# Rope factors loaded with x, repeated semaphore waits dropped, the mean matrix made on GpSimd, and 24 idle matmuls first on TensorE in place of 14

## The chip, the cores and the metric

One Trainium2 chip, 8 cores, two dies of four. Each core runs the same program on its own sequence of the batch, and no core talks to another. The metric is the device time of the slowest core, in microseconds (us). The median of three runs of the kernel before is 113.06 us (112.99 to 113.2).

## What is computed

A layer of linear attention with rope and decay, then a pre-norm block with softmax attention and four small experts, on x of shape (8, 512, 128) in float32:

```python
x = x + _L0_attn_ref(_layernorm(x), Wq, Wk, Wv, Wo, gn_weight, gn_bias)
#   q, k rotated by cos, sin; (q k^T / sqrt(8)) * decay, causal; @ v; group norm; @ Wo.T
x = x + _L0_ffn_ref(_layernorm(x), ...)
#   rms norm; q, k normed by head; causal softmax attention; residual;
#   rms norm; gate over 4 experts, top 2; experts of width 256 with gelu or silu; residual
```

16 heads of 8. The first 32 columns of the second attention's and of the experts' output are zero.

## The kernel before, in words

A core has 512 tokens in four tiles of 128, tokens on the partitions. All constants and activations live in SBUF, and the eight PSUM banks of 128x512 are handed out in turn. The order of all work is written out by hand in `TABLE` (L67 to L86), a list of steps with a two- or three-letter name each. Every engine's program walks the same list and takes the steps that it has a part in (`take`, L357; TensorE's loop at L704). So each engine works strictly in table order, and semaphores carry the data from one to the next. A bank is filled by TensorE, read by one other engine, and reused once that one's semaphore says so (`until_read`, L381).

The steps of the opening, in which the change lies:

- `WM n` (L686): n idle matmuls of 128x256 on a tile of zeros, bfloat16. The opening has `WM 14`, and 16 more entries of 4 are strewn over the table from `ST 0` on.
- `XT 0`, `XT 1` (L419): transposes of the two halves of x by TensorE, copied to `xT` by ScalarE.
- `LN 0`, `LN 1` (L887): mean and variance of the rows of x on VectorE, and the power of -1/2 on GpSimd (`lead_root`, L1166).
- `TB 0` to `TB 3`: the rope tables. The factors `decay`, `cos` and `sin` (96 columns) are multiplied out to 512 columns a tile; tiles 0 and 1 by VectorE (L1095), 2 and 3 by GpSimd (L1169). They wait for the load "turns".
- `W1` (L411): the weights of q, k and v times the matrix that takes the mean off, I - 1/C, so that the product is centred. TensorE, then copied over the weights by ScalarE (L731). It waits for the load "first" (192 KB).
- `Q1 t` (L424): the product of tile t with these weights. `RP t` (L898): rope on VectorE, which needs the table and the root. `V1 t`: the values, ScalarE.
- `HI`, `LO`, `QT`, `S1`, `SC`, `ST`, `RO`: q and k split in two parts and transposed, scores, the state between tiles, the output. `ST 0` (L433) is the first product after the four `Q1`; its matmul is a core's first of L438.

The queues. SyncE issues x in two halves, then "second", "third" and "experts" (L1231). ScalarE issues "turns" and then "first" (L839), loads its table and goes on with its steps. VectorE begins with zeros (L1105), then the mean matrix from the identity (L1107), then a memset of 128x2144 (`v1x`, L1108). GpSimd makes the identity with a memset and a select (L1186, L1188), then small constants, masks, `v2x` (L1206), and only then its steps: the root of `LN 0`, `TB 3`, `TB 2`, the root of `LN 1`.

On TensorE the waits of a step stand ahead of its first matmul. Some go through `once` (L371), which drops a wait for a semaphore that was waited for before, whatever the value. The others are issued at every step.

Of the kernel before, what the change touches and what calls it, by code (L numbers as in the profile page):

```python
# [15 lines left out]
CORES = 8  # L16
# [28 lines left out]

LOADS = {
    "first": (("qkv1", 3 * C),),
    "turns": (("decay", 2 * H), ("cos", NT * D), ("sin", NT * D)),
# [19 lines left out]
TB 1, WM 14 0, LN 0, XT 0, TB 0, W1, TB 3, TB 2, LN 1, Q1 0, XT 1, RP 0, V1 0, Q1 1, HI 1 1 0, RP 1, Q1 2, LO 1 1 0, HI 1 0 0  # L68
V1 1, Q1 3, ST 0, LO 1 0 0, HI 1 1 1, LO 1 1 1, WM 4 16, HI 1 0 1, LO 1 0 1, QT 1, S1 1 0, S1 0 0, RP 2, RP 3, S1 0 1, V1 2
S1 1 1, SC 0 0, SC 0 1, HI 1 1 2, WM 4 10, LO 1 1 2, V1 3, WM 4 8, ST 1, WM 4 4, HI 1 0 2, LO 1 0 2, SC 1 0, SC 1 1, RO 0  # L70
S1 0 3, QT 2, N1 0, GV 0, S1 0 2, GR 0, QT 0, S1 1 2, RO 1, CM, W2, GN 0, ON 0, SC 2 0, SC 2 1, S1 1 3, WT 0, WO1 0, X1 0, ST 2
N1 1, SC 3 0, SC 3 1, GV 1, Q2 0, Z 0, HV 0, GR 1, RO 2, HR 0, GN 1, RO 3, ON 1, WM 4 3, WQ 0, RM 0, HI 2 1 0, LO 2 1 0, N1 2
WT 1, WO1 1, HI 2 0 0, WM 4 1, GV 2, LO 2 0 0, GR 2, X1 1, WM 4 12, S2 1 0, S2 0 0, GN 2, Q2 1, HV 1, MX 0 0 0, ON 2, MX 0 0 1
WO1 2, X1 2, WT 2, HR 1, WQ 1, MX 0 1 1, RM 1, Q2 2, Q2 3, WM 4 11, HI 2 0 1, HV 2, WM 4 15, MT 0 0, HI 2 1 1, LO 2 0 1, SH 0 0
WQ 2, LO 2 1 1, HR 2, MX 0 1 0, WM 4 9, WM 4 5, S2 0 1, RM 2, S2 1 1, EX 0 0 0 0, EX 0 0 0 1, HI 2 1 2, WM 4 2, HI 2 0 2
MX 1 0 0, LO 2 1 2, LO 2 0 2, MT 0 1, MX 1 0 1, SH 0 1, MX 1 1 0, WM 4 13, S2 1 2, S2 1 3, S2 0 3, MT 1 0, SH 1 0, MX 1 1 1
S2 0 2, MX 3 0 0 1, EX 0 1 0 1, WM 4 14, Z 1, MT 1 1, MX 3 0 0 0, EX 1 0 0 1, SH 1 1, MX 3 0 1 1, EX 1 0 0 0, WM 4 6, MX 3 0 1 0
EX 1 1 0 1, MX 3 1 1 0, EX 1 1 0 0, WM 4 7, MX 2 0 1 1, MT 3 0, SH 3 0, MX 3 1 0 1, EX 0 1 0 0, PV 1 0 0, MX 3 1 0 0, EX 3 0 0 1
MX 3 1 1 1, EX 3 0 0 0, MX 2 0 0 0, PV 1 1 0, MT 3 1, SH 3 1, OT 1, MX 2 0 0 1, EX 3 0 1 1, MX 2 0 1 0, EX 3 0 1 0, PV 0 0 0
# [125 lines left out]
def build(nc, A):  # L205
# [3 lines left out]
    with ctx:  # L209
# [10 lines left out]
        w, constants = {}, {}  # L220
        for load, parts in LOADS.items():
# [18 lines left out]
        x_in = sb("x_in", [128, NT, C])  # L240
# [125 lines left out]
        def _(pe):  # L366
            P = nc.tensor

            waited = set()

            def once(done, n):  # L371

                if done not in waited:
                    waited.add(done)
                    pe.wait_ge(done, n)

            def until(done, ns):

                pe.wait_ge(S[done], max(ns))

            def until_read(units):  # L381

                last = {}
                for u in units:
                    if u and u[0] == "SC":
                        reader = ("p1_ready", "p1_copied")[u[2] % 2]
                    elif u:
                        reader = READ[u[0]] + (str(u[1] // PT) if u[0] == "PO" else "")
                    if u:
# [21 lines left out]
            def centred(k, source, done):  # L411

                def run():
                    pe.wait_ge(done, 1)
                    once(loaded[source], 16)
                    product((f"W{k}",), [mean[:, k - 1, :]], w[f"qkv{k}"], 3 * C)
                return run

            def xt(h):  # L419
                once(ident_made, 1)  # L420
                pe.wait_ge(x_loaded[h], 16)
                transposed(("XT", h), [x_in[:, t, :] for t in chunk(h, LEAD)])

            def q1(t):  # L424
                once(w1_ready, 1)
                pe.wait_ge(S["xT_ready"], NTH["XT", index(LEAD, t)])
                product(("Q1", t), [xT[:, tile(t)]], w["qkv1"], 3 * C)

            def qt(h):
                pe.wait_ge(S["qk1_ready"], NTH["RP", chunk(h, FIRST)[-1]])  # L430
                transposed(("QT", h), [qk[:, 0, t, :] for t in chunk(h, FIRST)])

            def st(t):  # L433

                pe.wait_ge(S["qk1_ready"], NTH["RP", t])
                pe.wait_ge(S["v1_ready"], NTH["V1", t])
                dst, = fill(("ST", t))
                last = P.matmul(dst[:, 0:C], qk[:, 1, t, :], values(v1x, t, SHIFT), start=True, stop=t == 0, skip_group_check=True)  # L438
                if t:
                    pe.wait_ge(S["state_ready"], t)  # L440
                    last = P.matmul(dst[:, 0:C], ident[:], state[:, t - 1, :], start=False, stop=True, skip_group_check=True)
                last.then_inc(filled, 1)

            def stacked(layer, s, t):

                pe.wait_ge(S[f"low{layer}"], NTH["LO", layer, s, index((FIRST, SECOND)[layer - 1], t)])
                once(ones_set, 1)
# [45 lines left out]
            def n1(h):  # L493

                pe.wait_ge(S["outT_ready"], NTH["RO", chunk(h, MID)[-1]])
                once(loaded["second"], 16)
                product(("N1", h), [cT[:, tile(t)] for t in chunk(h, MID)], w["centre"], C)

            def on(h):
                pe.wait_ge(S["gn_ready"], NTH["GN", h])  # L500
                transposed(("ON", h), [nat[:, t, :] for t in chunk(h, MID)])

            def wo1(h):
                pe.wait_ge(S["onT_ready"], NTH["ON", h])
                product(("WO1", h), [cT[:, tile(t)] for t in chunk(h, MID)], w["o1"], C)

            def wt(h):
# [4 lines left out]
                pe.wait_ge(S["onT_ready"], NTH["ON", h])  # L512
                P.matmul(dst[:, 0:n], w["o1"], cT[:, columns(MID, h)], start=False, stop=True, skip_group_check=True).then_inc(filled, 1)

            def q2(t):
                once(w2_ready, 1)
                pe.wait_ge(S["hT_ready"], NTH["WT", index(MID, t)])
                product(("Q2", t), [xT[:, tile(t)]], w["qkv2"], 3 * C)

            def maxima_begin(t, x, pair, *part):  # L520

                until("copied2", [NTH["S2", 1, k] for k in range(t + 1)] + [NTH["S2", 0, t]])
                once(masks_made, 1)
# [31 lines left out]
            def scores_begin(t, x, kp, pair):  # L555
                pe.wait_ge(shift_ready[t][x], 16)
# [45 lines left out]
            def weigh(t, x, kp):  # L602
# [7 lines left out]
                if x == 0 and kp == 0:  # L610
                    pe.wait_ge(S["v2_ready"], NTH["Q2", t])
                    once(v2_ones, 1)
# [10 lines left out]
            def n2(t):  # L623
                pe.wait_ge(S[f"oT_ready{t // PT}"], NTH["OT", t])
# [18 lines left out]

            def layer(name, weights, sources, ready=("xfT_ready", "XF"), blocks=2):

                def run(c):
                    pe.wait_ge(S[ready[0]], NTH[ready[1], c])
                    once(loaded["experts"], 16)
# [16 lines left out]
            def down_first(t):  # L665

                c = index(CHUNKS, t)
                if t == chunk(c)[0]:
                    for ready, name in (("u0_ready", "U0"), ("h1_ready", "H1"), ("u3_ready", "U3")):
                        pe.wait_ge(S[ready], NTH[name, c])  # L670
# [40 lines left out]
        def _(act):  # L711
# [127 lines left out]
            for name in ("turns", "first"):  # L839
                act.dma_start(constants[name][:], A[name]).then_inc(loaded[name], 16)  # L840
# [18 lines left out]
        def _(dve):  # L859
# [235 lines left out]
            def rope_table(t):  # L1095
# [3 lines left out]
                dve.wait_ge(loaded["turns"], 16)  # L1099
# [6 lines left out]
            dve.wait_ge(ident_made, 1)  # L1106
            V.tensor_scalar(mean[:, 0, :], ident[:], -1.0 / C, None, ALU.add).then_inc(mean_made, 1)  # L1107
# [7 lines left out]
        def _(pool):  # L1115
# [53 lines left out]
            def rope_table(t):  # L1169
# [3 lines left out]
                pool.wait_ge(loaded["turns"], 16)  # L1173
# [41 lines left out]
        def _(sp):  # L1215
            x_v = A["x"].rearrange("p (t c) -> p t c", c=C)
# [14 lines left out]
            for h in range(HALVES):  # L1231
                sp.dma_start(x_in[:, PT * h:PT * h + PT, :], x_v[:, PT * h:PT * h + PT, :]).then_inc(x_loaded[h], 16)
# [53 lines left out]
```

## Time and profile before

| | |
|---|---|
| median of 3 runs | 113.06 us (112.99 to 113.2) |
| the profiled execution, its own time | 113.21 us |
| its span, slowest core (core 7) | 111.4 us |
| spans of the 8 cores | 107.0 to 111.4 us |
| busy: TensorE, VectorE, ScalarE, GpSimd | 94%, 72%, 62%, 38% |
| share of the chain: VectorE, DMA, ScalarE | 10%, 5%, 2% |

The span runs from a core's first instruction to its last; the profiled execution's own time is 1.8 us more. Times in the rows are from the start of the core's span. A page shows the slowest core, and the trace holds all eight. Matmuls overlap: the duration of one is longer than its distance to the next, so groups are compared by their starts. A float32 product of the program stands as two matmuls in the trace.

### The profile page before, as it was taken

How to read it: one execution, taken by the hardware profiler on the slowest of the kernel's cores; microseconds unless marked ns; L12 is line 12 of the kernel's file. 1: busy time of each engine (PE TensorE's matmuls, PEld its weight loads, DVE VectorE, ACT ScalarE, POOL GpSimd, SP SyncE). 2: the span in 40 equal slices, each digit the busy share in tenths (PEclk: the TensorE clock that was granted, in tenths of full speed). 3: DMA queues.
4: the chain of work that ended last, by engine and by line, in shares of the span. 5: the costliest groups of instructions: out<-in, count | busy, mean ns of one | idle time of the engine just before them, and what ended most of it. 6: DMA issues, size and time to landing. Idle time of an engine off the chain costs nothing.

```text
span 111.4 us, 3236 instructions; the slowest of 8 cores (107.0 to 111.4 us)
## 1 busy us (share of the span) xinstructions
PE 104.3 (94%) x1220; PEld 83.0 (74%) x1220; DVE 80.0 (72%) x260; ACT 69.0 (62%) x177; POOL 42.1 (38%) x89
## 2 busy tenths in 40 slices
PE   6639999999999999998999999999999999999991
PEld 4316588979777567776877768788778889999990
DVE  4863779856987999999999987827101555689861
ACT  3211759989969549946794779688996437650020
POOL 6995003504750132320785027657050333090000
PEclk9985599999999999999999999999999999999999
DMA  2999300000000000000000000000000000000011
GB/s 44 181 280 303 129 0 0 9 0 6 3 0 6 0 0 3 1 1 7 4 0 7 0 1 6 1 6 1 6 0 0 3 0 6 0 0 6 0 47 47
DMA packets 1679, 3.11 MB, mean 28 GB/s; under 512 B 320, under 2 KB 1408, under 8 KB 1536
## 3 DMA queue, kind: packets, MB, share of 16 engines
q1 hardware_dynamic: 1376, 2.66, 8.8%
q10 hardware_dynamic: 288, 0.25, 0.9%
q8 instruction: 10, 0.16, 0.6%
q14 instruction: 5, 0.04, 0.1%
HBM read 2.61 MB, written 0.26 MB: 26 GB/s over the span
## 4 chain that ended last, share of the span: by engine, by line
PE 78%; DVE 10%; DMA 5%; ACT 2%; issue 1%; ACTq 0%; DVEq 0%
PE bank L654 16%; PE bank L408 11%; PE bank L618 9%; PE bank L401 8%; PE bank L565 7%; PE bank L661 6%; PE bank L540 6%; PE bank L692 5%; DMA sb_first<-first_dram 5%; DVE mneg L995 3%; PE bank L458 2%; PE bank L528 2%; PE bank L488 2%; DVE p L929 1%; PE bank L553 1%
## 5 line engine op out<-in xcount | busy, mean ns | idle before, releaser
L995 DVE TENSOR_REDUCE mneg<-bank 128x1 f32<-128x512 f32 (+3 forms) x48 | 25.5, 594 | 1.5 <-PE bank L540 1.3
L808 ACT ACTIVATE p<-bank 128x512 f32<-128x512 f32 (+1 forms) x48 | 21.6, 535 | 4.4 <-PE bank L565 4.1
L1137 POOL TENSOR_SCALAR_AFFINE_SELECT p<-p 128x256 f32<-128x256 f32 x32 | 12.5, 411 | 20.9 <-ACT p L808 20.2
L834 ACT ACTIVATE p<-bank 128x256 f32<-128x256 f32 (+2 forms) x21 | 9.0, 434 | 14.3 <-PE bank L654 13.8
L692 PE MATMUL bank<-zeros 128*128 128x256 bf16 x78 | 12.1, 299 | 1.1 <-DVE zeros L1105 1.1
L565 PE MATMUL bank<-q_s,k_s 32*128 32x128 f32 x160 | 11.3, 280 | 0.0
L540 PE MATMUL bank<-k_s,q_s 32*128 32x128 f32 (+3 forms) x64 | 11.3, 389 | 0.0
L618 PE MATMUL bank<-p,v2x 128*32 128x128 f32 x320 | 11.0, 276 | 0.0
L1128 POOL TENSOR_SCALAR_AFFINE_SELECT p<-p 128x512 f32<-128x512 f32 x8 | 4.9, 636 | 14.2 <-ACT p L759 14.2
L565 PEld LDWEIGHTS bank<-q_s,k_s 32*128 32x128 f32 x160 | 9.3, 184 | 1.2 <-issue 0.9
L692 PEld LDWEIGHTS bank<-zeros 128*128 128x128 bf16 x78 | 7.7, 107 | 3.3 <-DVE zeros L1105 1.1
L654 PE MATMUL bank<-p,sb_experts 128*128 128x128 f32 (+1 forms) x60 | 10.2, 314 | 0.0
L654 PE MATMUL bank<-xfT,sb_experts 128*128 128x128 f32 (+1 forms) x54 | 9.5, 316 | 0.0
L618 PEld LDWEIGHTS bank<-p,v2x 128*32 128x32 f32 x320 | 8.1, 109 | 1.4 <-issue 0.9
L654 PEld LDWEIGHTS bank<-p,sb_experts 128*128 128x128 f32 x60 | 8.4, 191 | 0.4
L540 PEld LDWEIGHTS bank<-k_s,q_s 32*128 32x128 f32 x64 | 5.3, 182 | 3.3 <-issue 1.7
L654 PEld LDWEIGHTS bank<-xfT,sb_experts 128*128 128x128 f32 x54 | 7.3, 191 | 0.7 <-issue 0.4
L661 PE MATMUL bank<-sb_experts,p 128*128 128x96 f32 x64 | 7.7, 275 | 0.1
L661 PEld LDWEIGHTS bank<-sb_experts,p 128*128 128x128 f32 x64 | 7.4, 192 | 0.2 <-ACT p L834 0.2
L408 PE MATMUL bank<-sb_first,xT 128*128 128x384 f32 x8 | 5.7, 867 | 0.6 <-ACT sb_first L734 0.6
L929 DVE TENSOR_TENSOR p<-bank,tri 128x512 f32<-128x512 f32 x8 | 5.1, 683 | 1.1 <-PE bank L458 1.1
L1072 DVE SCALAR_TENSOR_TENSOR x_in<-bank,wts,x_in 128x96 f32<-128x96 f32 x16 | 4.8, 316 | 1.5 <-PE bank L661 1.2
(159 smaller groups left out, 207.0 us busy)
## 6 DMA issues: line engine op xcount, KB each, us to landing
sb_experts<-experts_dram SPq DMA_DIRECT2D x1, 1600.0 KB, 10.8
sb_third<-third_dram SPq DMA_DIRECT2D x1, 258.0 KB, 6.2
x_in<-x_dram SPq DMA_DIRECT2D x2, 128.0 KB, 4.2
sb_second<-second_dram SPq DMA_DIRECT2D x1, 194.0 KB, 6.0
sb_first<-first_dram ACTq DMA_DIRECT2D x1, 192.0 KB, 5.4
q_s<-mT SPq DMA_DIRECT2D x8, 4.0 KB
out_dram<-x_in SPq DMA_DIRECT2D x1, 128.0 KB, 1.9
out_dram<-x_in SPq DMA_DIRECT2D x2, 64.0 KB, 1.6
```

The lines of the kernel that those rows point to most:

```text
L401: last = P.transpose(dst[:, tile(i)], src, ident[:])
L408: last = P.matmul(dst[:, n * i:n * i + n], src, weights, start=True, stop=True, skip_group_check=True)
L540: last = P.matmul(dst[j][:, n * i:n * i + n], qks[0][rows, 2 * x + a, tile(t)], qks[1][rows, 2 * x + a, 0:n], start=False, stop=True, skip ...
L565: last = P.matmul(dst[j][:, tile(r)], qks[1][rows, 2 * x + a, tile(ks[i])], qks[0][rows, 2 * x + a, tile(t)], start=True, stop=True, skip_ ...
L618: last = P.matmul(bank(("PO", t))[SW * j:SW * j + SW, 128 * x:128 * x + 128], v2x[:, k, at:at + SW], p2[t, x, kp][:, j, a, i, :], start=a ...
L654: last = P.matmul(dst[:, nt * m:nt * m + nt], w[weights][:, n * k + 128 * m:n * k + 128 * m + 128], src, start=k == 0, stop=k == len(sourc ...
L661: last = P.matmul(dst[:, n * CM:(n + 1) * CM], hid[:, k, tile(i)], w[f"dn{e}"][:, k * CM:(k + 1) * CM], start=k == 0, stop=k == 1, skip_gr ...
L692: P.matmul(banks[b][:, 0:TH], zeros[:, 0:128], zeros[:, 0:TH], start=True, stop=True, skip_group_check=True)
L808: A_(p2[t, x, kp][:, j].rearrange("p a k n -> p (a k n)"), src[:, 0:256 * len(keys(t, kp))], ACT.Exp, scale=float(D) ** -0.5).then_inc(S[" ...
L834: A_(hidden[c][dst][:, 0:blocks, :].rearrange("p m n -> p (m n)"), src[:, 0:128 * len(chunk(c)) * blocks], func, **affine)\
L995: V.tensor_reduce(out, scores, AX.X, ALU.max, negate=True).then_inc(S["max_read"], 1)
L1137: Q.affine_select(out=diag, in_=diag, compare_op=ALU.is_ge, fill=0.0, base=0, pattern=[[0, 2], [1, 128]], channel_multiplier=-1).then_inc( ...
```

## The change

The rope factors travel in front of x in one tensor, `lead`, whose first transfer holds the 96 columns of factors and tiles 0 and 1 of x. TensorE's waits all go through one helper that drops a wait if the same semaphore was waited for before with at least the same value. The mean matrix is made by GpSimd with a memset and a select, beside the identity, and VectorE's instruction for it is gone. In the table `WM 14 0` becomes `WM 24 0`; the table is wrapped anew, and no other entry differs.

```diff
+TURNS = (("decay", 2 * H), ("cos", NT * D), ("sin", NT * D))
+LEADING = sum(n for _, n in TURNS)
 LOADS = {
     "first": (("qkv1", 3 * C),),
-    "turns": (("decay", 2 * H), ("cos", NT * D), ("sin", NT * D)),
...
-TB 1, WM 14 0, LN 0, XT 0, TB 0, W1, TB 3, TB 2, LN 1, Q1 0, XT 1, RP 0, V1 0, Q1 1, HI 1 1 0, RP 1, ...
+TB 1, WM 24 0, LN 0, XT 0, TB 0, W1, TB 3, TB 2, LN 1, Q1 0, XT 1, RP 0, V1 0, Q1 1, HI 1 1 0, RP 1
...
+        lead = sb("lead", [128, LEADING + NT * C])
...
-        x_in = sb("x_in", [128, NT, C])
+        x_in = lead[:, LEADING:].rearrange("p (t c) -> p t c", c=C)
...
-            waited = set()
-
-            def once(done, n):
-
-                if done not in waited:
-                    waited.add(done)
+            reached = {}
+
+            def await_(done, n):
+
+                if reached.get(done, 0) < n:
+                    reached[done] = n
                     pe.wait_ge(done, n)
 
             def until(done, ns):
 
-                pe.wait_ge(S[done], max(ns))
+                await_(S[done], max(ns))
...
(every other pe.wait_ge and once of TensorE likewise)
...
-            for name in ("turns", "first"):
-                act.dma_start(constants[name][:], A[name]).then_inc(loaded[name], 16)
+            act.dma_start(constants["first"][:], A["first"]).then_inc(loaded["first"], 16)
...
-                dve.wait_ge(loaded["turns"], 16)
+                dve.wait_ge(x_loaded[0], 16)
...
             V.memset(zeros[:], 0.0).then_inc(zeros_made, 1)
-            dve.wait_ge(ident_made, 1)
-            V.tensor_scalar(mean[:, 0, :], ident[:], -1.0 / C, None, ALU.add).then_inc(mean_made, 1)
             V.memset(v1x[:], 0.0).then_inc(v1_cleared, 1)
...
-                pool.wait_ge(loaded["turns"], 16)
+                pool.wait_ge(x_loaded[0], 16)
...
-            Q.memset(ident[:], 0.0).then_inc(ident_cleared, 1)
+            Q.memset(ident[:], 0.0)
+            Q.memset(mean[:, 0, :], -1.0 / C).then_inc(ident_cleared, 1)
             pool.wait_ge(ident_cleared, 1)
             select(ident[:], ALU.not_equal, 1.0, 1).then_inc(ident_made, 1)
+            select(mean[:, 0, :], ALU.not_equal, 1.0 - 1.0 / C, 1).then_inc(mean_made, 1)
...
-            for h in range(HALVES):
-                sp.dma_start(x_in[:, PT * h:PT * h + PT, :], x_v[:, PT * h:PT * h + PT, :]).then_inc(x_loaded[h], 16)
+            for h, columns_of in enumerate((slice(0, LEADING + PT * C), slice(LEADING + PT * C, LEADING + NT * C))):
+                sp.dma_start(lead[:, columns_of], A["x"][:, columns_of]).then_inc(x_loaded[h], 16)
```

## Rows read from the trace of the kernel before

**Rows 1.** The list of cores: span, mean granted clock of TensorE.
```profile
core 1: 107.6 us, clock 1.000
...
core 4: 108.8 us, clock 1.000
core 5: 108.7 us, clock 1.000
core 6: 110.6 us, clock 1.000
core 7: 111.4 us, clock 0.969
```
**Rows 2.** The page, part 4: the chain that ended last, by engine.
```profile
PE 78%; DVE 10%; DMA 5%; ACT 2%; issue 1%; ACTq 0%; DVEq 0%
```
**Rows 3.** Timeline of core 7, TensorE: start, duration, engine, line, operation, count.
```profile
1.11 3.08 PE L692 MATMUL bank<-zeros 128*128 128x256 bf16 x14 [1.11 <-DVE zeros L1105]
...
4.26 0.41 PE L401 MATMUL bank<-ident,x_in 128*128 128x128 f32 x2
...
6.79 1.05 PE L408 MATMUL bank<-sb_first,mean 128*128 128x384 f32 x2 [2.11 <-DMA sb_first<-first_dram]
...
14.12 0.43 PE L438 MATMUL bank<-v1x,qk 128*128 128x128 f32 x2
```
**Rows 4.** Timeline of core 1, TensorE and VectorE.
```profile
5.24 0.88 PE L408 MATMUL bank<-sb_first,mean 128*128 128x384 f32 x2 [0.91 <-DMA sb_first<-first_dram]
...
7.75 0.61 DVE L905 SCALAR_TENSOR_TENSOR sq<-bank,lead_y,turn 128x128 f32<-128x128 f32 x2 [0.39 <-PE bank L408]
...
9.70 0.38 PE L438 MATMUL bank<-v1x,qk 128*128 128x128 f32 x2
```
**Rows 5.** Timeline of core 4, TensorE.
```profile
6.46 0.88 PE L408 MATMUL bank<-sb_first,mean 128*128 128x384 f32 x2 [1.29 <-DMA sb_first<-first_dram]
...
10.92 0.38 PE L438 MATMUL bank<-v1x,qk 128*128 128x128 f32 x2
```
**Rows 6.** Timeline of core 5, TensorE.
```profile
4.07 0.63 PE L401 MATMUL bank<-ident,x_in 128*128 128x128 f32 x2
4.63 1.62 PE L408 MATMUL bank<-sb_first,mean 128*128 128x384 f32 x2
...
11.43 0.38 PE L438 MATMUL bank<-v1x,qk 128*128 128x128 f32 x2
```
**Rows 7.** Timeline of core 6, TensorE.
```profile
5.37 1.62 PE L408 MATMUL bank<-sb_first,mean 128*128 128x384 f32 x2 [0.67 <-DMA sb_first<-first_dram]
...
13.10 0.39 PE L438 MATMUL bank<-v1x,qk 128*128 128x128 f32 x2
```
**Rows 8.** Busy time by stretch, core 7: stretch, length, PE, PEld, DVE, ACT, POOL, PEclk, DMA, GB/s.
```profile
9.00:10.00 1.00, 1.00 (x3) 0.38 (x2) 0.00 (x0) 0.00 (x0) 0.89 (x2) 0.50 0.99 294
```
**Rows 9.** The chain in order of time, core 7: four later idle matmuls.
```profile
14.54 0.44 PE bank L692 x4
```
**Rows 10.** Timeline of core 7, ScalarE's queue, GpSimd and VectorE.
```profile
0.79 0.41 ACTq L840 DMA_DIRECT2D sb_turns<-turns_dram  x1
1.23 0.45 ACTq L840 DMA_DIRECT2D sb_first<-first_dram  x1
1.23 0.29 POOL L1184 TENSOR_SCALAR_AFFINE_SELECT ident<-ident 128x128 f32<-128x128 f32 x1 [0.24 <-POOL ident L1186]
1.56 1.55 DVE L1107 TENSOR_SCALAR mean<-ident 128x128 f32<-128x128 f32 x1 [0.51 <-POOL ident L1184]
...
4.33 0.76 DVE L1101 TENSOR_TENSOR turn<-sb_turns 128x256 f32<-128x256 f32 x2 [0.31 <-DMA sb_turns<-turns_dram]
...
6.06 0.81 POOL L1121 TENSOR_TENSOR lead_y<-lead_v,mhalf 128x2 f32<-128x2 f32 x1 [0.21 <-DVE lead_v L890]
...
7.35 0.17 DVE L890 TENSOR_SCALAR lead_v<-mv 128x2 f32<-128x2 f32 x1
```
**Rows 11.** Timeline of core 5, VectorE.
```profile
5.44 1.26 DVE L890 TENSOR_SCALAR lead_v<-mv 128x2 f32<-128x2 f32 x1
```

More of the change, by code:

```diff
@@ new lines @@
+SC 1 1, RO 0, S1 0 3, QT 2, N1 0, GV 0, S1 0 2, GR 0, QT 0, S1 1 2, RO 1, CM, W2, GN 0, ON 0, SC 2 0
+SC 2 1, S1 1 3, WT 0, WO1 0, X1 0, ST 2, N1 1, SC 3 0, SC 3 1, GV 1, Q2 0, Z 0, HV 0, GR 1, RO 2, HR 0
+GN 1, RO 3, ON 1, WM 4 3, WQ 0, RM 0, HI 2 1 0, LO 2 1 0, N1 2, WT 1, WO1 1, HI 2 0 0, WM 4 1, GV 2, LO 2 0 0, GR 2
+X1 1, WM 4 12, S2 1 0, S2 0 0, GN 2, Q2 1, HV 1, MX 0 0 0, ON 2, MX 0 0 1, WO1 2, X1 2, WT 2, HR 1, WQ 1, MX 0 1 1
+RM 1, Q2 2, Q2 3, WM 4 11, HI 2 0 1, HV 2, WM 4 15, MT 0 0, HI 2 1 1, LO 2 0 1, SH 0 0, WQ 2, LO 2 1 1, HR 2, MX 0 1 0, WM 4 9
@@ new lines @@
+OT 0, MX 2 1 0 0, EX 3 1 0 1, EX 3 1 0 0, N2 1, MX 2 1 0 1, PV 3 0 0, N2 0, Z 2, MX 2 1 1 0, SH 2 0, EX 2 0 1 0, EX 2 0 1 1, PV 3 1 0, AO 0, MT 2 1
+SH 2 1, EX 3 1 1 1, EX 2 0 0 0, EX 2 0 0 1, WO2 0, PV 3 0 1, PV 3 1 1, Y 0, T2 0, OT 3, T3 0, EX 2 1 0 0, EX 2 1 0 1, PV 2 0 0, N2 3, XF 0
+PV 2 0 1, EX 2 1 1 0, EX 2 1 1 1, PV 2 1 0, D3 0, AO 1, U0 0, PV 2 1 1, L1 0, WO2 1, U3 0, OT 2, N2 2, Y 1, T2 1, T3 1
+G 0, AO 2, L2 0, WO2 2, Y 2, U 0, T2 2, T3 2, H1 0, XF 1, L3 0, XF 2, GT 1, U 1, GX 1, G 1
@@ L86 @@
+D3 1, L1 1, L1 2, U0 2, RT 1, U3 1, U0 1, G 2, GT 0, H1 1, L2 1, U 2, D3 2, GT 2, GX 0, GX 2
+RT 0, L2 2, U3 2, H1 2, DA 0, DA 3, RT 2, DA 1, DB 0, DA 2, L3 1, OUT 0, L3 2, DB 1, OUT 1, DB 2
+OUT 2
 """
@@ L220, in build @@
         w, constants = {}, {}
+        lead = sb("lead", [128, LEADING + NT * C])
+        at = 0
+        for name, n in TURNS:
+            w[name] = lead[:, at:at + n]
+            at += n
         for load, parts in LOADS.items():
@@ L413, in run @@
                 def run():
-                    pe.wait_ge(done, 1)
-                    once(loaded[source], 16)
+                    await_(done, 1)
+                    await_(loaded[source], 16)
                     product((f"W{k}",), [mean[:, k - 1, :]], w[f"qkv{k}"], 3 * C)
@@ L419, in xt @@
             def xt(h):
[L420 to L421 removed]
+                await_(ident_made, 1)
+                await_(x_loaded[h], 16)
                 transposed(("XT", h), [x_in[:, t, :] for t in chunk(h, LEAD)])
             def q1(t):
[L425 to L426 removed]
+                await_(w1_ready, 1)
+                await_(S["xT_ready"], NTH["XT", index(LEAD, t)])
                 product(("Q1", t), [xT[:, tile(t)]], w["qkv1"], 3 * C)
             def qt(h):
[L430 removed]
+                await_(S["qk1_ready"], NTH["RP", chunk(h, FIRST)[-1]])
                 transposed(("QT", h), [qk[:, 0, t, :] for t in chunk(h, FIRST)])
             def st(t):
[L435 to L436 removed]
+                await_(S["qk1_ready"], NTH["RP", t])
+                await_(S["v1_ready"], NTH["V1", t])
                 dst, = fill(("ST", t))
@@ L444, in stacked @@
             def stacked(layer, s, t):
-                pe.wait_ge(S[f"low{layer}"], NTH["LO", layer, s, index((FIRST, SECOND)[layer - 1], t)])
-                once(ones_set, 1)
+                await_(S[f"low{layer}"], NTH["LO", layer, s, index((FIRST, SECOND)[layer - 1], t)])
+                await_(ones_set, 1)
                 transposed((f"S{layer}", s, t), [stack[s][:, t, J * g:J * g + J, :].rearrange("p j s -> p (j s)") for g in range(G)])
@@ L493, in n1 @@
             def n1(h):
-                pe.wait_ge(S["outT_ready"], NTH["RO", chunk(h, MID)[-1]])
-                once(loaded["second"], 16)
+                await_(S["outT_ready"], NTH["RO", chunk(h, MID)[-1]])
+                await_(loaded["second"], 16)
                 product(("N1", h), [cT[:, tile(t)] for t in chunk(h, MID)], w["centre"], C)
             def on(h):
-                pe.wait_ge(S["gn_ready"], NTH["GN", h])
+                await_(S["gn_ready"], NTH["GN", h])
                 transposed(("ON", h), [nat[:, t, :] for t in chunk(h, MID)])
             def wo1(h):
-                pe.wait_ge(S["onT_ready"], NTH["ON", h])
+                await_(S["onT_ready"], NTH["ON", h])
                 product(("WO1", h), [cT[:, tile(t)] for t in chunk(h, MID)], w["o1"], C)
@@ L610, in weigh @@
                 if x == 0 and kp == 0:
-                    pe.wait_ge(S["v2_ready"], NTH["Q2", t])
-                    once(v2_ones, 1)
+                    await_(S["v2_ready"], NTH["Q2", t])
+                    await_(v2_ones, 1)
                     fill(("PO", t))
@@ L646, in run @@
                 def run(c):
-                    pe.wait_ge(S[ready[0]], NTH[ready[1], c])
-                    once(loaded["experts"], 16)
+                    await_(S[ready[0]], NTH[ready[1], c])
+                    await_(loaded["experts"], 16)
                     dst, = fill((name, c))
@@ L669, in down_first @@
                     for ready, name in (("u0_ready", "U0"), ("h1_ready", "H1"), ("u3_ready", "U3")):
-                        pe.wait_ge(S[ready], NTH[name, c])
+                        await_(S[ready], NTH[name, c])
                 dst, = fill(("DA", t))
@@ L1279 @@
     x = a("x").reshape(CORES, NT, 128, C).transpose(0, 2, 1, 3).reshape(CORES, 128, NT * C)
-    A["x"] = nc.dram_tensor("x_dram", (128, NT * C), _mybir.dt.float32, kind="ExternalInput").ap()
+    turns = cat([parts[n] for n, _ in TURNS], 1)
+    A["x"] = nc.dram_tensor("x_dram", (128, LEADING + NT * C), _mybir.dt.float32, kind="ExternalInput").ap()
     A["out"] = nc.dram_tensor("out_dram", (1, T, C), _mybir.dt.float32, kind="ExternalOutput").ap()
     build(nc, A)
-    maps = [dict(send, x_dram=_np.ascontiguousarray(x[c])) for c in range(CORES)]
+    maps = [dict(send, x_dram=_np.ascontiguousarray(cat([turns, x[c]], 1))) for c in range(CORES)]
     r = _run(nc, maps, core_ids=list(range(CORES)))
```

59 lines of the change are left out of this document (23 added, 36 removed).

## The prediction, made before the change was run

> **What bounds the kernel now.** I read the list of cores first. The time is that of the slowest core, and the eight do the same work in 107.0 to 111.4 us; cores 1, 4, 5, 6 and 7 stand in [rows 1]. So the question is where a core loses up to 4 us. The chain that ended last is 78% TensorE [rows 2]: from the middle on, TensorE's own queue is the bound, and idle matmuls inside it are carried as work.
>
> Then I read TensorE's timeline on those cores up to the first "ST" matmul (L438) [rows 3 to 7]. It starts at 9.70, 10.92, 11.43, 13.10 and 14.12 us on cores 1, 4, 5, 6 and 7. Taken from the spans, that leaves 97.9, 97.9, 97.3, 97.5 and 97.3 us. A microsecond lost before L438 reaches the end whole.
>
> What happens before it, on core 7 [rows 3]: 14 idle matmuls from 1.11 us, the transposes of x at 4.26, then 2.1 us of idleness until the weights "first" land, the W1 product at 6.79, L438 at 14.12. Two things differ between cores. The landing of "first" sets when W1 starts: 5.24 on core 1, 6.46 on core 4. TensorE's clock sets how long the way from W1 to L438 is: 4.46 us on cores 1 and 4, where W1 took 0.88; 6.80, 7.73 and 7.33 us on cores 5, 6 and 7 [rows 3 to 7]. On cores 5 and 6 W1 took 1.62 us, so TensorE was still at 1.2 GHz. On core 7 W1 took 1.05, at 2.4 GHz for most of it, and the granted clock was 0.50 by 9 us [rows 8]: it fell after the 2.1 us of idleness. The clock before L438 is the larger loss, up to 3.3 us of the slowest core.
>
> The mean granted clock of cores 5 and 6 reads 1.000 [rows 1] while their W1 runs at half speed, so I trust durations. The Trainium skill, "TensorE: Matmul & The Clock Gate", under "Seeing it yourself", says that recorded clock events can be unreliable and should be checked against durations; this trace agrees (1.62 against 0.88 us). Who believed the column would leave core 6 at its 110.6 us, and get 110.6 + 1.8 = 112.4 us.
>
> **The change, part by part.**
>
> *24 idle matmuls for 14.* The 14 take 2.96 us from 1.11 to where the transposes are next in the queue on cores 5 (4.07) and others: 0.211 us each, half speed, against 0.44 us for four (0.11 each) later [rows 3, 6, 9]. The ten added cost 2.1 us where the clock stays low until they end, which is then 1.11 + 24 x 0.211 = 6.18 us. Where it rises at 3.9, as on core 7 (transposes in 0.41 us against 0.63 on core 5), 13 are done and 11 remain at 0.11: they end at 5.1. On core 7 this lies inside the 2.1 us of idleness and keeps it from growing long; on core 5, whose W1 started at 4.63, it is on the path. What it buys: 5.07 us of unbroken work on every core before W1, in place of 2.96, and at most about 0.9 us of idleness after it. Core 1 had 0.91 us there and kept its clock [rows 4]. So I expect 2.4 GHz from W1 on everywhere.
>
> *Rope factors with x.* The 48 KB leave ScalarE's queue, so the issue of "first" moves from 1.23 us to where the factors' issue stood, 0.79, beside SyncE's first: 0.44 earlier [rows 3, 10]. On core 7 W1 started 5.56 us after that issue, on the landing; from 0.79 that is 6.35 in place of 6.79. Bounds: no gain (the same bytes share the same engines), and twice the 0.44, should the factors' packets have held up its own as well. I take 0.44, the row's own shift. Against it: x's first half grows from 128 to 176 KB, and LN and the tables now wait for one landing. The first table started at 4.33 on core 7, on its landing [rows 10]. Lower bound: no delay. Upper bound: it lands like "first", of similar size, at 6.35. VectorE's work from the first table to the last of LN took 4.33 to 7.52, 3.2 us [rows 10], so it would be done at 9.55, and L438 comes 1.95 us after "RP 0" starts (L905 at 7.75 to L438 at 9.70 on core 1 [rows 4]): 11.5, hardly later than the forecast below. I take 4.6: done at 7.8, hidden. The same holds for the transposes, behind the idle matmuls. GpSimd's own tables wait for the same landing, but stand behind LN's root and are wanted only by RP 2. The second half of x follows on SyncE's queue as before; XT 1 comes after Q1 0.
>
> *Mean matrix on GpSimd.* VectorE loses one instruction of 1.55 us and starts clearing v1x at about 1.1 in place of 2.18 [rows 10]; nothing waits for that. GpSimd gains a select (0.29) and a memset of the same 128 columns, which I bound by another 0.29: up to 0.58 us ahead of all that it does [rows 10]. The identity, selected from 1.23 to 1.52, is ready at 1.8, with the transposes at 5.1 or later. Its root for LN 0 (6.06 to 6.87) ends near 7.45, RP 0 needs it at 8.0 or later: hidden, and the cover is that margin of 0.5 us. VectorE's 128x128 form took 1.55 us beside GpSimd's early work; on core 5 one of only two elements, in LN 0, took 1.26 us [rows 10, 11]. The Trainium skill, "SBUF — State Buffer", under "Who interferes with whom", has VectorE's tensor_scalar and GpSimd excluding each other for a whole instruction; the trace agrees. By that rule GpSimd's clearing of v2x, now later, would stop LN 0 on every core as on core 5; that adds at most 1.26 us to VectorE's 7.8, RP 0 at 9.06, L438 at 11.0: still under the forecast.
>
> *Repeated waits.* Following the order of steps through the code, TensorE has 416 waits of which 188 ask for no more than an earlier one of the same semaphore. Nothing becomes free earlier, since each was satisfied. What could go is queue time. The nearest row is "issue" in the chain, 1% of the span or 1.1 us, other engines' included [rows 2]. Bounds: 0 and 1.1 us. I take 0.2, as most of it lies at handovers to VectorE and ScalarE.
>
> **The sum.** The slowest core is then one whose clock rises late: idle matmuls end at 6.18, the transposes (0.56 us at half speed, 4.07 to 4.63 on core 5) at 6.74. "First" is there by 6.35, so W1 starts at 6.74, and with 4.46 us of way at full speed and some 0.05 for a W1 begun slow L438 starts at 11.25. A core with an early rise and the latest landing comes to 6.35 + 4.46 = 10.8. To the end: 97.8 us (97.9 on the cores with fast Q1, 97.3 to 97.5 on the others). Span 11.25 + 97.8 - 0.2 = 108.85, against 111.4: 2.55 us less. The profiled execution took 113.21 us for its span of 111.4, 1.8 more; it lies 0.15 above the median of 113.06. 108.85 + 1.8 = 110.65, so I say 110.7 us, 2.1% faster.
>
> **Rivals.**
> 1. *One core's clock still falls or comes late.* "First" may land later than 6.35 (two large transfers now start together), and the idleness after the transposes opens again on a core whose idle matmuls ended at 5.1. Then W1 at 6.4 to 6.8 with a way of some 6 to 6.8 us (core 5) gives L438 at 12.4 to 13.6; with 97.5 to the end the span is 109.9 to 111.1 and the time 111.7 to 112.9. For it: eight chances per run, and core 7 did this. Against it: the gap shrinks from 2.1 to at most 0.9 us.
> 2. *Slower: 24 matmuls do not raise the clock.* Cores 5 and 6 were busy from 1.1 us through W1 but for 0.7 us, and still ran at half speed. Should a core stay so through Q1, W1 starts at 6.8 and the way is core 6's 7.73: L438 at 14.5, span 111.9, time 113.7. The point where it decides: the clock must still be low past 9 us. Against it: on cores 1, 4 and 7 it was up after 14 idle matmuls, transposes or a little more.
> 3. *The waits were worth their upper bound.* TensorE's queue runs ahead in dense stretches anyway, which speaks against; it would give 109.8.
> 4. *The added part is paid for, the clock was not the cause:* cores differ for another reason, and only the 0.44 us of the earlier issue stays: 112.6. Against it, the halved W1.
>
> **How the numbers follow.** Forecast 0.68; rival 1 0.15; rival 2 0.05; rival 3 0.08; rival 4 0.04. The forecast's own width is about 110.2 to 111.2: phases of the rise differ per execution. The range 109.8 to 112.3 holds the forecast, rival 3 and the lower half of rival 1. A measurement of this kernel tells about 0.2% (0.23 us) from no change. Faster by more than that: the forecast, rivals 1 and 3, and most of rival 4, less a little for the top of rival 1: 0.90. Within: 0.05. Slower: rival 2, 0.05.
>
> **What would show it.** Right: W1 takes about 0.9 us (or begins slow and ends fast) on every core, the way from W1 to L438 is 4.4 to 4.7 us on all eight, L438 starts by 11.4 on the slowest, the spans lie within 2 us, no granted clock of 0.50 from 7 to 14 us, and span less L438's start stays 97.3 to 97.9. That last number shows the waits: 97.6 or more, they did nothing; below 97, they paid. "First" should be issued at 0.79 and land 0.4 us sooner. VectorE should wait for TensorE before RP 0, not TensorE for VectorE. Wrong: a core with a way over 5.5 us, W1 waiting for its weights past 6.5, or RP 0 held by LN or the tables.

## The result and the profile after

The changed kernel takes 110.28 us (median of 4, 110.14 to 110.63) against 113.03 us for the kernel before beside it: ratio 0.9762, 95% interval 0.9734 to 0.9789. The forecast was 110.7 us, with a range of 109.8 to 112.3. The span of its profiled execution is 108.5 us (forecast 108.85).

All comparisons leave out executions in which several cores of one die ran far below their clock (three of e1's eight, among them the profiled one, whose cores 0 to 3 alone are read below, and one of e10's six took 123 to 127 us in that way) and those over 1.5% above the kernel's fastest; where the second kind is the finding itself, in e1, e8 and e11, the single times are given too.

The list of cores of the changed kernel, which answers to [rows 1]:

```profile
core 0: 108.5 us, clock 1.000
...
core 2: 108.4 us, clock 1.000
...
core 5: 107.4 us, clock 0.996
core 6: 107.6 us, clock 1.000
core 7: 107.4 us, clock 0.998
```

The spans now lie within 1.1 us, where they lay within 4.4. TensorE's timeline on core 0, the slowest, up to the first ST product, whose line is now L445 (it answers to [rows 3]; L415 with `mean` is W1):

```profile
1.11 5.30 PE L699 MATMUL bank<-zeros 128*128 128x256 bf16 x24 [1.11 <-DVE zeros L1111]
...
6.21 0.63 PE L408 MATMUL bank<-ident,lead 128*128 128x128 f32 x2
...
6.63 0.98 PE L415 MATMUL bank<-sb_first,mean 128*128 128x384 f32 x2
...
8.20 0.91 PE L415 MATMUL bank<-sb_first,xT 128*128 128x384 f32 x2 [0.58 <-ACT sb_first L741]
...
11.20 0.38 PE L445 MATMUL bank<-v1x,qk 128*128 128x128 f32 x2
```

And on core 6, where the clock rose early:

```profile
1.11 4.14 PE L699 MATMUL bank<-zeros 128*128 128x256 bf16 x24 [1.11 <-DVE zeros L1111]
5.09 0.38 PE L408 MATMUL bank<-ident,lead 128*128 128x128 f32 x2
5.31 0.81 PE L415 MATMUL bank<-sb_first,mean 128*128 128x384 f32 x2
...
9.70 0.41 PE L445 MATMUL bank<-v1x,qk 128*128 128x128 f32 x2
```

Read the two together. On core 0 the transposes stand at 6.21, so all 24 idle matmuls ran at half speed; they took 0.63 us, at half speed too, and W1 began slow and ended fast (0.98 us). Q1 0 at 8.20 is fast. On core 6 the clock rose among the idle matmuls, which end 1.1 us sooner. Neither has an idle mark ahead of W1: the weights are there. From there to the first ST product it is 4.57 and 4.39 us; before, it was up to 7.73 [rows 3 to 7].

The page, part 6 (the issues of the opening: KB, us to landing), and the timeline of core 0, other engines, against [rows 10]:

```profile
sb_first<-first_dram ACTq DMA_DIRECT2D x1, 192.0 KB, 3.7
lead<-x_dram SPq DMA_DIRECT2D x1, 176.0 KB, 3.5
```

```profile
0.79 0.40 ACTq L846 DMA_DIRECT2D sb_first<-first_dram  x1
...
1.62 0.29 POOL L1188 TENSOR_SCALAR_AFFINE_SELECT mean<-mean 128x128 f32<-128x128 f32 x1
...
4.32 0.76 DVE L1107 TENSOR_TENSOR turn<-lead 128x256 f32<-128x256 f32 x2 [1.02 <-DMA lead<-x_dram]
...
5.79 0.22 DVE L896 TENSOR_SCALAR lead_v<-mv 128x2 f32<-128x2 f32 x1
...
6.16 0.71 POOL L1125 TENSOR_TENSOR lead_y<-lead_v,mhalf 128x2 f32<-128x2 f32 x1
...
9.25 0.61 DVE L911 SCALAR_TENSOR_TENSOR sq<-bank,lead_y,turn 128x128 f32<-128x128 f32 x2 [1.73 <-PE bank L415]
```

VectorE waits 1.73 us for TensorE ahead of RP 0, so LN, tables and root are hidden. On the other seven cores the wait is 0.21 to 1.40 us, least where the clock rose earliest (core 6). The weights land at 0.79 + 3.7 = 4.5 us, where they landed a little before 6.79 on core 7.

### The profile page after: what moved, and what is told of

It is laid out like the page before. It is cut to its first block, busy times and chain, and to the rows that moved or that the text cites. A ratio compares the mean times of both kernels' runs of the same rounds, so it can differ in the third digit from the quotient of the medians.

```text
span 108.5 us, 3143 instructions; the slowest of 8 cores (107.4 to 108.5 us)
## 1 busy us (share of the span) xinstructions
PE 103.6 (95%) x1230; PEld 83.1 (77%) x1230; DVE 79.1 (73%) x259; ACT 68.9 (64%) x177; POOL 42.4 (39%) x91
## 4 chain that ended last, share of the span: by engine, by line
PE 75%; DVE 15%; ACT 5%; issue 2%; POOL 1%; DVEq 0%
PE bank L661 16%; PE bank L699 10%; PE bank L408 8%; PE bank L415 6%; PE bank L668 6%; PE bank L625 6%; PE bank L547 6%; PE bank L572 6%; DVE mneg L1001 3%; PE bank L465 2%; PE bank L535 2%; PE bank L495 2%; ACT p L815 2%; DVE p L935 1%; DVE sq L911 1%
## 5 line engine op out<-in xcount | busy, mean ns | idle before, releaser
L699 PE MATMUL bank<-zeros 128*128 128x256 bf16 x88 | 14.3, 312 | 1.1 <-DVE zeros L1111 1.1
L699 PEld LDWEIGHTS bank<-zeros 128*128 128x128 bf16 x88 | 9.1, 111 | 4.0 <-DVE zeros L1111 1.1
L727 ACT ACTIVATE xT<-bank 128x256 f32<-128x256 f32 (+1 forms) x5 | 1.7, 346 | 7.3 <-PE bank L408 5.6
L1078 DVE SCALAR_TENSOR_TENSOR lead<-bank,wts,lead 128x96 f32<-128x96 f32 x16 | 4.8, 316 | 1.5 <-PE bank L668 1.2
```

The lines of the kernel that those rows point to most:

```text
L699: P.matmul(banks[b][:, 0:TH], zeros[:, 0:128], zeros[:, 0:TH], start=True, stop=True, skip_group_check=True)
```

## The experiments

The table gives, from TensorE's timelines on the eight cores of each profiled execution, the latest start of W1, the way from W1 to the first ST product, and that product's latest start. Times and ratios are medians against the kernel before on the same chip.

| kernel | time, us | ratio (interval) | latest W1 | way | latest ST |
|---|---|---|---|---|---|
| before | 113.03 | 1 | 6.79 | 4.46 to 7.73 | 14.12 |
| changed | 110.28 | 0.9762 (0.9734, 0.9789) | 6.63 | 4.38 to 4.57 | 11.20 |
| changed, again | 110.36 | 0.9772 (0.9749, 0.9794) | 6.63 | 4.39 to 4.59 | 11.22 |
| e1, 14 idle | 110.05 to 112.01 | 0.9769 (0.9740, 0.9798) | 5.27 | 4.60 to 6.44 | 11.71 |
| e2, only 24 idle | 110.65 | 0.9807 (0.9784, 0.9830) | 6.67 | 4.39 to 4.57 | 11.20 |
| e3, waits back | 110.50 | 0.9780 (0.9755, 0.9805) | 6.63 | 4.39 to 4.44 | 11.07 |
| e4, mean on VectorE | 110.43 | 0.9776 (0.9739, 0.9813) | 6.63 | 4.38 to 4.62 | 11.25 |
| e5, factors apart | 110.38 | 0.9779 (0.9741, 0.9817) | 6.83 | 4.38 to 4.63 | 11.29 |
| e6, 19 idle | 109.73 | 0.9719 (0.9682, 0.9755) | 5.57 | 4.38 to 5.06 | 10.63 |
| e7, 34 idle | 111.27 | 0.9851 (0.9814, 0.9888) | 7.87 | 4.39 to 4.40 | 12.26 |
| e8, weights late | 111.79 to 114.34 | 0.9969 (0.9934, 1.0005) | 7.86 | 4.46 to 6.05 | 13.71 |
| e9, 19 and 3 | 109.78 | 0.9742 (0.9715, 0.9769) | 5.57 | 4.39 to 5.07 | 10.63 |
| e10, 17 idle | 109.96 | 0.9751 (0.9721, 0.9780) | 5.14 | 4.39 to 5.06 | 10.20 |
| e11, 19, apart | 109.81 to 113.03 | 0.9813 (0.9751, 0.9875) | 5.63 | 4.39 to 5.14 | 10.72 |

"Way" is the time from the start of W1 to the start of the first ST product. For e1 it is that of cores 0 to 3.

Two theories were set against each other at the start. A: what the ten matmuls buy is TensorE's clock. B: the earlier landing of the weights does it.

**The changed kernel again**, as the mark of its group.

> The changed kernel once more, as the mark for the others of this group. Both theories: 110.1 to 110.7 us, ratio to the kernel before 0.974 to 0.979.

It came as expected: 110.20 to 110.42 us.

**e1, 14 idle matmuls.**

```diff
-TB 1, WM 24 0, LN 0, ...
+TB 1, WM 14 0, LN 0, ...
```

> The whole change, but with 14 idle matmuls at the start as before. Theory A (the clock is what the ten matmuls buy): W1 starts by about 4.7 us on every core, but on a core whose clock is still low it takes 1.6 us and the way from W1 to the first ST product is 6.8 to 7.7 us, so that product starts at 11.5 to 12.4 us on the slowest core and the time is 110.8 to 111.7 us, slower than with 24. Theory B (the earlier landing of the weights does it, the idle matmuls are ballast): W1 at 4.7 us, way 4.46 us, time 108.3 us, faster than with 24.

Five executions took 110.05, 110.08, 110.29, 110.77 and 112.01 us. Theory B's 108.3 us is out: W1 started by 5.27 us on cores 0 to 3, over a microsecond sooner than with 24, and nothing was gained. Theory A named the mechanism and overstated its size: four of the five times lie below its 110.8 to 111.7 us. On core 3 the clock stayed low,

```profile
4.82 0.66 PE L408 MATMUL bank<-ident,lead 128*128 128x128 f32 x2 [0.54 <-DMA lead<-x_dram]
5.27 1.49 PE L415 MATMUL bank<-sb_first,mean 128*128 128x384 f32 x2
7.34 1.65 PE L415 MATMUL bank<-sb_first,xT 128*128 128x384 f32 x2 [0.58 <-ACT sb_first L741]
...
11.71 0.38 PE L445 MATMUL bank<-v1x,qk 128*128 128x128 f32 x2
```

through W1 and Q1 0, a way of 6.44 us; on cores 0 to 2 it rose in W1 or before Q1 0 (ways of 4.60 to 5.10 us). With the weights there in time, 14 idle matmuls give the same typical time as 24 and a worse spread.

**e2, the kernel before with 24 idle matmuls and nothing else.**

```diff
-TB 1, WM 14 0, LN 0, ...
+TB 1, WM 24 0, LN 0, ...
```

> The kernel before with 24 idle matmuls and nothing else of the change. Theory A: no core is left at half speed after W1, W1 starts at 6.7 to 6.8 us on the slowest, time 110.5 to 111.2 us, nearly the whole gain. Theory B: the weights land as late as before and ten matmuls are added, so 113.0 us or up to 1 us more.

110.59 to 110.87 us in five executions: theory A, and 2.3 of this group's 2.6 us from this one number. All ways are 4.39 to 4.57 us. B said 113.0 or more. Core 5, which waited longest for its weights, has W1 and Q1 0 fast:

```profile
5.78 0.38 PE L401 MATMUL bank<-ident,x_in 128*128 128x128 f32 x2
6.67 0.88 PE L408 MATMUL bank<-sb_first,mean 128*128 128x384 f32 x2 [0.50 <-DMA sb_first<-first_dram]
8.13 0.91 PE L408 MATMUL bank<-sb_first,xT 128*128 128x384 f32 x2 [0.58 <-ACT sb_first L734]
```

**e3, TensorE's repeated waits issued again.**

```diff
             def await_(done, n):
 
+                pe.wait_ge(done, n)
+
+            def once(done, n):
+
                 if reached.get(done, 0) < n:
                     reached[done] = n
...
(the calls that went through `once` in the kernel before do so again)
```

> The whole change, but with TensorE's 188 repeated waits issued again. Forecast of the prediction: 0.2 us slower than the changed kernel, span less the start of the first ST product 97.5 instead of 97.3 us. Rival (the waits sat in TensorE's queue ahead of weight loads): up to 1.1 us slower. Rival (they are free): the same within 0.1 us.

The times do not resolve it (110.50 against 110.36, intervals overlap). The traces do a little: the span less the start of the first ST product, over the eight cores, has the median 97.7 us here (97.5 to 98.0) and 97.7 in e2, which has the waits as well, against 97.5 (97.3 to 97.9) and 97.4 (97.3 to 97.9) in the two profiled executions of the changed kernel, and 97.4 to 97.55 in e4, e5 and e7, which drop the waits too. So roughly 0.15 to 0.35 us for 188 waits, about the 0.2 that was forecast; e3 and e2 are two executions, and no more. The bound of 1.1 us is out.

**e4, the mean matrix on VectorE.**

```diff
+            dve.wait_ge(ident_made, 1)
+            V.tensor_scalar(mean[:, 0, :], ident[:], -1.0 / C, None, ALU.add).then_inc(mean_made, 1)
             V.memset(v1x[:], 0.0).then_inc(v1_cleared, 1)
...
-            Q.memset(ident[:], 0.0)
-            Q.memset(mean[:, 0, :], -1.0 / C).then_inc(ident_cleared, 1)
+            Q.memset(ident[:], 0.0).then_inc(ident_cleared, 1)
...
-            select(mean[:, 0, :], ALU.not_equal, 1.0 - 1.0 / C, 1).then_inc(mean_made, 1)
```

> The whole change, but VectorE makes the mean matrix from the identity again, ahead of clearing v1x. Theory A (hidden, as costed in the prediction): the same as the changed kernel within 0.2 us, VectorE waits for TensorE before RP 0 on every core. Rival (the earlier clearing of v1x frees VectorE, or GpSimd's root is late): a difference of 0.3 to 0.5 us one way or the other, with RP 0 waiting for something else than TensorE.

The same time. On all eight cores VectorE waited for TensorE ahead of RP 0, by 0.44 to 1.55 us. This part of the change is worth nothing either way.

**e5, the factors in a tensor of their own**, issued by ScalarE ahead of "first", as before the change.

```diff
-            act.dma_start(constants["first"][:], A["first"]).then_inc(loaded["first"], 16)
+            for name in ("turns", "first"):
+                act.dma_start(constants[name][:], A[name]).then_inc(loaded[name], 16)
...
(the tensor of x loses the 96 columns; TB waits for the load "turns" again)
```

> The whole change, but the rope factors are a tensor of their own again, issued by ScalarE ahead of the weights. Theory A (24 idle matmuls cover the landing): the weights land 0.4 us or more later, W1 is held by them on one to three cores, on none of which the idle matmuls ended late, and the time stays within 0.2 us of the changed kernel. Rival (the landing sets the slowest core): 0.4 to 0.8 us slower.

The same time, 110.38 us. W1 was held by its weights on cores 1 and 3. Core 3:

```profile
1.11 4.53 PE L696 MATMUL bank<-zeros 128*128 128x256 bf16 x24 [1.11 <-DVE zeros L1109]
5.48 0.38 PE L405 MATMUL bank<-ident,lead 128*128 128x128 f32 x2
6.83 0.88 PE L412 MATMUL bank<-sb_first,mean 128*128 128x384 f32 x2 [0.96 <-DMA sb_first<-first_dram]
```

So 24 idle matmuls hide what the merged transfer gains. Core 1 waited 1.31 us for its weights, and the clock held on both.

**e6, 19 idle matmuls.** The same edit as e1, with 19.

> The whole change with 19 idle matmuls in place of 24. Half speed until they end: 1.11 + 19 x 0.211 = 5.1 us, transposes to 5.7, W1 then begins at half speed on the cores whose clock rises late. Theory A: the first ST product at 10.2 to 11.0 us on the slowest, 0.2 to 0.8 us faster than 24, if the clock rises before or in Q1 0 on all cores; a core that misses it takes a way of 6.4 us or more, and the runs then spread up to 111.7 us as with 14. Rival (the count does not matter once the weights land early): 0.5 us faster in every run.

109.60 to 109.99 us in six executions, ratio 0.9719: 0.6 us faster than with 24, and in the profiled execution no core missed the rise. One of the two slowest cores, 4:

```profile
1.11 4.24 PE L699 MATMUL bank<-zeros 128*128 128x256 bf16 x19 [1.11 <-DVE zeros L1111]
5.14 0.63 PE L408 MATMUL bank<-ident,lead 128*128 128x128 f32 x2
5.57 1.49 PE L415 MATMUL bank<-sb_first,mean 128*128 128x384 f32 x2
7.63 0.91 PE L415 MATMUL bank<-sb_first,xT 128*128 128x384 f32 x2 [0.58 <-ACT sb_first L741]
```

W1 ran slow, Q1 0 fast. One slow W1 (0.68 us more) costs less than five idle matmuls at half speed (1.06 us). The time does not separate theory A from its rival, as 109.73 us fits both; the slow W1 on core 4 and e1 and e10, where still fewer gained nothing more, speak for A.

**e7, 34 idle matmuls.**

> The whole change with 34 idle matmuls in place of 24. Theory A: the clock is up before they end, so the ten more cost 0.11 us each or little more, W1 starts at 7.5 to 7.9 us on the slowest core, the way stays 4.39 us, the first ST product at 12.0 to 12.4 us, time 111.2 to 111.7 us. Rival (idle matmuls always run at half speed at the start): 2.1 us slower, 112.4 us.

111.27 us, theory A: 0.85 to 1.0 us for ten against the kernels with 24, 0.1 us each. Core 1, the slowest, has W1 at 7.87 and

```profile
1.11 6.70 PE L699 MATMUL bank<-zeros 128*128 128x256 bf16 x34 [1.11 <-DVE zeros L1111]
7.65 0.38 PE L408 MATMUL bank<-ident,lead 128*128 128x128 f32 x2
```

34 in 6.54 us to the transposes (7.65), 0.19 each in the mean: some 28 at 0.211 and the rest at 0.11, if these two sizes are all (an estimate). Idle matmuls cost double while the clock is low, and on this core it was low until about 7 us.

**e8, the weights land late.**

```diff
-            act.dma_start(constants["first"][:], A["first"]).then_inc(loaded["first"], 16)
...
-            for name in ("second", "third", "experts"):
+            for name in ("second", "first", "third", "experts"):
```

> The whole change, but SyncE issues the weights of W1 behind the load second, at about 2.1 us, so that they land at 6.5 to 7.5 us and idleness opens again between the transposes and W1, the more the earlier a core's idle matmuls ended. Theory A (idleness ahead of W1 makes the clock fall, whatever ran before): on one or more of the cores with over 1.3 us of it the way from W1 to the first ST product is 5.9 us or more, and that product starts at 12.5 us or later on the slowest: 111.8 to 113.2 us. Rival (24 idle matmuls keep the clock up through such a gap): ways of 4.4 to 4.6 us everywhere, the product at 11.9 us at most, 111.0 us.

This is rival 1 of the prediction by force. Twelve executions took 111.79 to 114.34 us, six of them 113.69 or more; the median of all twelve is 113.32, and the table's ratio stands for the lower six alone. In eleven of them one to three cores had a mean granted clock of 0.970 or 0.985 and a span 1 to 3 us over most others. In the 32 executions with 24 or 34 idle matmuls and the weights issued by ScalarE (the changed kernel, e2 to e5, e7) no core read under 0.996. Core 7 of the profiled one, TensorE's timeline and the stretches with the granted clock (eighth column):

```profile
6.20 0.42 PE L408 MATMUL bank<-ident,lead 128*128 128x128 f32 x2
7.66 0.88 PE L415 MATMUL bank<-sb_first,mean 128*128 128x384 f32 x2 [1.03 <-DMA sb_first<-first_dram]
9.12 1.14 PE L415 MATMUL bank<-sb_first,xT 128*128 128x384 f32 x2 [0.58 <-ACT sb_first L741]
...
13.71 0.38 PE L445 MATMUL bank<-v1x,qk 128*128 128x128 f32 x2
```

```profile
9.00:10.00 1.00, 0.88 (x2) 0.44 (x3) 0.00 (x0) 0.07 (x1) 1.00 (x2) 0.84 1.01 294
10.00:11.00 1.00, 1.00 (x4) 0.76 (x3) 0.60 (x3) 0.28 (x1) 0.05 (x1) 0.50 1.08 346
```

W1 was fast, and the clock fell in Q1 0, after 1.03 and 0.58 us of idleness. But core 0 waited longer and kept its clock:

```profile
7.63 0.88 PE L415 MATMUL bank<-sb_first,mean 128*128 128x384 f32 x2 [2.22 <-DMA sb_first<-first_dram]
9.09 0.91 PE L415 MATMUL bank<-sb_first,xT 128*128 128x384 f32 x2 [0.58 <-ACT sb_first L741]
```

So A holds in that idleness ahead of W1 lets the clock fall after 24 idle matmuls too, and the rival of 4.4 to 4.6 us everywhere is out; but the length of the gap alone does not tell on which core. Over the profiled executions of the kernel before, e2, e5 and e8, W1 waited 0.9 us or more for its weights on twelve cores. The clock fell before the first ST product on four of them (gaps of 1.03, 1.45, 1.92 and 2.11 us) and held on eight (0.91 to 2.22 us). On no core did it fall after a shorter gap.

**e9, 19 idle matmuls and 3 more between W1 and Q1 0.**

```diff
-TB 1, WM 24 0, LN 0, XT 0, TB 0, W1, TB 3, TB 2, LN 1, Q1 0, ...
+TB 1, WM 19 0, LN 0, XT 0, TB 0, W1, TB 3, TB 2, LN 1, WM 3 0, Q1 0, ...
```

> 19 idle matmuls first and 3 more between W1 and Q1 0, where TensorE is idle for 0.58 us while ScalarE copies the weights. Theory A: at full speed the 3 take 0.33 us and hide in the gap; they make late cores rise no sooner. The same as with 19 alone within 0.2 us, 109.6 to 109.9 us. Rival (the gap is what holds the clock down on late cores): 0.2 to 0.4 us faster than 19 alone.

109.71 to 110.05 us, the same as 19 alone by time (the two were timed in different groups, so the ratios 0.9742 and 0.9719 are each against another mark). The 0.58 us gap does not hold late cores down.

**e10, 17 idle matmuls.**

> 17 idle matmuls. They end by 4.7 us and the transposes by 5.3. Theory A: 0.1 to 0.3 us faster than 19 in executions where every core's clock rises before Q1 0, but a core can now miss the rise (way 6.4 us or more, as with 14), so the runs spread from 109.4 up to 111.7 us. Rival: as tight as 19 and 0.4 us faster, 109.3 us.

Neither. 109.77 to 110.04 us in five executions, no spread and no gain over e9 beside it (ratios 0.9751 and 0.9742). In the profiled executions the latest ST product starts 0.4 us sooner (10.20 against 10.63), yet the spans of the slowest cores are 107.8 and 108.0 us: on the slowest core of e10 97.65 us are left after that product, against 97.4 in e6. What takes the rest back was not looked into. From 19 down to 17 the count is flat.

**e11, 19 idle matmuls with the factors apart.** The edits of e5 and e6.

> 19 idle matmuls with the rope factors in a tensor of their own ahead of the weights. With 24 the later landing was hidden; with 19 the transposes end at 5.1 to 5.8 us. Theory A: W1 is held by the weights on several cores, up to 6.8 us as with 24 and the factors apart, so the time is that of 24, 110.2 to 110.7 us, and a clock may fall. Rival (the landing never matters): 109.7 us like 19 alone.

109.81, 110.03, 110.26, 111.56, 111.77 and 113.03 us. In the two of 111.56 and 111.77 the slowest cores had a mean clock of 0.984; in the one of 113.03 the slowest read 1.000. The profiled execution was a good one, with no gap over 0.1 us ahead of W1, so the late landing behind the bad ones is argued from e5, not seen. What is shown is the pairing: with the merged transfer 19 held within 0.4 us in six executions, without it it spread over 3.2 us, with a median of all six of 110.91 us. Neither expectation held: one of the six lies in 110.2 to 110.7 us, and three are slower.

## Why the prediction was right, and where it was not

**The opening carries to the end whole:** right. The first ST product moved from 14.12 to 11.20 us on the slowest core, 2.92 us, and the span fell by 2.9. The remainder was put at 97.6 us and is 97.3 on that core, which is most of the 0.35 us by which the span was forecast too long. The 1.8 us around the span held (110.27 - 108.5).

**24 idle matmuls at 0.211 us, ending at 6.18:** right, the transposes stand at 6.20 or 6.21 on the slowest cores of five profiled executions with 24 (in the sixth, e5, the slowest core waited for its weights). From there to W1 was put at 0.56 us and is 0.42; W1 at 6.63 for 6.74. "5.07 us of unbroken work on every core" contradicts the forecast's own 5.1 us for the end on cores whose clock rises early: core 6 had 3.98 us, and kept its clock.

**2.4 GHz from W1 on, on every core:** right in every profiled execution with 24 or 34 idle matmuls and the weights in time, ways of 4.38 to 4.63 us; on the latest cores W1 itself began slow, as the sum had allowed. The slowest ST product was forecast at 11.25 and came at 11.20; W1 was 0.11 us earlier and the way 0.06 longer than forecast (4.57 for 4.51). That the clock survives "at most about 0.9 us of idleness" was not put to the test by the changed kernel, where W1 waited on none of sixteen cores. It was in e2 and e5 (waits of up to 1.31 us, no fall), and e8 has a fall after 1.03.

**The rope factors with x:** the step that failed is "I take 0.44". With the factors apart (before, e2, e5, e11) the weights landed 3.2 to 5.5 us after an issue at 1.23, on 32 cores: at 6.7 us at the latest. With the factors in x's transfer (changed kernel twice, e3, e4, e6, e7) it is 3.0 to 4.2 us after 0.79, on 48 cores: at 5.0 at the latest. The worst landing moved by 1.7 us, and even the upper bound of 0.88 was too small. It did not spoil the sum, because the landing ended under the idle matmuls, as e5 shows. But it hid the true choice: with the landing at 5.0 us the weights need 19 idle matmuls at most (they end at 5.14 us at half speed), not 24. The x transfer was expected at 4.6 and came at 4.3 on core 0.

**The mean matrix on GpSimd, hidden:** right (e4). LN 0's two-element instruction was said to be stopped on every core, by at most 1.26 us, by the rule of the Trainium skill ("SBUF — State Buffer", "Who interferes with whom"), that VectorE's tensor_scalar and GpSimd can exclude each other for a whole instruction. The traces agree. In the second execution of the changed kernel, core 5 has

```profile
4.58 1.85 POOL L1212 MEMSET v2x<- 128x2112 f32 x1
5.19 1.26 DVE L896 TENSOR_SCALAR lead_v<-mv 128x2 f32<-128x2 f32 x1
```

and both end at 6.4 us. In the first execution it took 0.17 to 0.50 us, and on all cores where it began before 5.9 us it ended with the clearing of v2x, at 6.0. In e5 and e8 it took up to 1.51 us, still hidden behind TensorE.

**Repeated waits, 0.2 us:** borne out by the traces, below what the times can tell (e3). The test named for it (97.6 or more, they did nothing) was useless: the remainder varies by 0.6 us over cores of one execution.

**The rivals.** Rival 1 did not occur in the eight executions of the changed kernel; e8 shows that it exists. It cost up to 114.3 us there against 112.9 in the prediction, with W1 held until 7.86 us, later than the 6.8 that the rival assumed. Rival 2, a clock that stays low through 24 idle matmuls, was not seen. Rivals 3 and 4 are ruled out by e3 and by e2.

**Where the 2.7 us come from.** The two causes overlap. Idle matmuls alone give 2.3 us (e2), the rest of the change gives 2.6 in the typical execution (e1), and both give 2.6 to 2.75. That it is the early landing which does it within the rest is argued from e3 and e4, where the waits and the mean matrix brought little or nothing, and from e11; no run has 14 idle matmuls and the merged transfer as the only change. Either is enough to keep most cores from a slow Q1; the 24 make it sure, and then cost on the slowest core what a shorter opening would gain. A version that beats both kernels is e6, 19 idle matmuls: 109.73 us.

## What to carry to other kernels

Where eight cores do the same work and the slowest counts, compare the cores stage by stage: a stage whose length differs among them, with the rest equal, is the whole prize, and durations of one product tell TensorE's clock. Idle matmuls ahead of the first real work are worth their time as long as they fill the wait for the input, so that TensorE does not idle ahead of it. Each costs double until the clock has risen, so give as many as the last input needs to land, and try fewer once the landing is known. The first product need not be fast: with 19, the best count here, W1 ran at half speed on the slowest cores. Pull small transfers out of the queue ahead of the input that everything waits for.

## What the runs showed of the hardware that was not expected

A 48 KB transfer of 384-byte rows ahead of a 192 KB one on the same queue went with a landing up to 5.5 us after the issue of the latter, and without it at most 4.2 (32 and 48 cores); it is not so every time, as the latest of e11's eight cores took 4.3. The Trainium skill, "DMA: Bandwidth & Descriptors", under "Specifications", puts the least transfer for full rate at 512 bytes; these rows lie under it, and inside x's transfer they are part of rows of 1408 bytes. Whether their size or their place in the queue did it, no run here separates.

TensorE's clock fell on a core with gaps of 1.03 and 0.58 us and held on one with 2.22 and 0.58 in the same execution (e8). The mean granted clock reads 1.000 on core 3 of e1, whose W1 and Q1 0 ran at half speed (1.49 and 1.65 us against 0.81 and 0.91).
